# Bias loads issued by GpSimd instead of SP in an attention and feed-forward kernel on eight cores

## The chip, the cores and the metric

The kernel runs on the eight cores of one Trainium2 chip, two cores to each of the four batch entries. The metric is the device time in microseconds (us) of the slowest core. Each core has TensorE (PE in the profile; its weight loads are PEld), VectorE (DVE), ScalarE (ACT), GpSimd (POOL) and SyncE (SP), and 16 DMA engines that they share.

## The reference

For x of 4 x 2048 x 256 the block computes, on the normalised rows `xn`, an attention with 16 heads of 16 columns and a feed-forward part, and adds both to x:

```
xn     = layernorm(x)
energy = q @ k.T + bias_table[clip(i - j + 2047, 0, 498)]     # per head, q = xn @ Wq + bq, ...
att    = softmax(energy / (sqrt(256) * clip(temperature, 0.1, 10)))
attn   = concat_heads(att @ v) @ Wp + bp
ffn    = gelu(xn @ bin(w1).T + b1) @ bin(w2).T + b2           # bin(w): sign(w) times the row's mean |w|
out    = x + attn + ffn
```

The clip makes the relative bias a constant of the head except for keys more than 1549 tokens ahead of their query, so it has to be added to a few tiles of each head alone.

## The kernel before

Each core has every second token of one batch entry as its 1024 queries, in two chunks of 512, and all 2048 tokens as keys. A head with one chunk of queries is a *round*; there are 32 rounds, and round h belongs to head n = h // 2.

A round has two passes. In the first, `max_unit` (L576) multiplies queries with keys into one of three PSUM banks, and VectorE reduces each 128x512 tile to row maxima (`reduce_unit`, L1030); for four tiles in the first round of a head, where the bias varies, it adds the head's float32 bias from the tile `bias_max` in the same instruction (L1042), and it waits for that load at L1038. `take_peak` (L1047) joins the maxima. GpSimd splits the peak into two float16 parts (`split_peak`, L1258, three short instructions, L1264 to L1266), TensorE transposes them (`turn_peak`, L648), VectorE copies the rows (L1057), and SP stores them with two DMAs into the rows of `q_stack` that stand beside the head's queries (`load_peak`, L445). In the second pass `scores` (L600) multiplies keys with queries and peak in one go; for the last two pairs of key tiles in the first round of a head it adds the bias, as four small products with the float16 tile `bias_exp` (L618), behind a wait at L614. ScalarE takes exponentials of 128x1024 (L817), TensorE multiplies them with the values (`times_v`, L634), and GpSimd splits the sum into two float16 parts (`split_att`, L1231, L1168 and L1237) that TensorE adds up over the tiles (`sum_att`, L644). The feed-forward part is spread between these rounds; GpSimd has three passes for each of its 16 hidden tiles (`split_hidden`, L1268: L1274, L1168, L1278).

The order of all this is written out by hand, one letter per step, in `ORDER` (L88). `schedule` turns it into one list, and each engine walks through that list from front to back and does the steps that are its own, each behind the semaphore waits that the step needs. An engine works strictly in this order, so a step that waits holds up all that the same engine has behind it; engines run ahead of each other as far as the waits let them.

Both kinds of bias lie in DRAM, made at the start from the table. For each of the 16 heads two letters bring them in, each into one of two buffers: "%" is `load_bias` (L425: 640 KB, 128 partitions with two pieces of 2560 bytes each, into `bias_max`), "&" is `load_bias16` (L435: 256 KB, four pieces of 512 bytes in each partition, into `bias_exp`). From head 2 on each waits until the head two before has been read for the last time. Both are steps of SP (L487 to L490). SP's other steps in the list are the stack loads "#" (`load_stack`, L413: eight DMAs that put a head's rows of q and k into one of three slots of `q_stack` and `k_stack`, behind a wait for the exponentials of the head that had the slot) and `load_peak`, at the letter "T". GpSimd's are the splits named above, at "k", "d" and "h", besides some work of the start.

Around three places with such loads, and a fourth, the list has these steps, by their number in it (it has 1351):

```
step 239 bias16 of head 1, 247 bias of head 2, 248 att_split 0, 252 peak 3, 263 first use of bias_max of head 2
step 583 peak 12, 590 bias16 of head 5, 593 att_split 9, 594 turn 12, 599 first use of bias_exp of head 5
step 796 att_split 14, 800 bias16 of head 8, 804 and 807 hidden passes, 811 peak 18
step 895 bias of head 11, 897 bias16 of head 9, 905 peak 20, 909 stack load of head 11
```

Of the kernel before, what the change touches and what calls it, by code (L numbers as in the profile page):

```python
# [19 lines left out]
P = 128  # L20
# [10 lines left out]
TPC = CHUNK // P  # L31
QCHUNKS = OWN // CHUNK
# [15 lines left out]
TAB = 768  # L48
NEAR = 384
VARIED = 256  # L50
WIDE = CHUNK + P
# [10 lines left out]
UNITS = CHUNKS * TPC  # L62
SPAN = UNITS // 2
TILES = QT
# [143 lines left out]
EXP_DONE = {t: a[0] + 1 for k, a in STEPS if k == "exp" for t in a[1]}  # L208
TURNED = {a[1]: a[0] + 1 for k, a in STEPS if k == "turn"}
ALPHA_DONE = [a[0] + 1 for k, a in STEPS if k == "alpha"][0]  # L210
MAX_DONE = {a[1]: a[0] + 1 for k, a in STEPS if k == "max"}
# [18 lines left out]
def build(nc, x, wq, bq, wk, bk, wv, bv, wp, bp, tab, temperature, w1t, b1, w2t, b2, out):  # L230
    with ExitStack() as ctx:
        def sb(name, shape, dt=F32):
            return ctx.enter_context(nc.sbuf_tensor(name, shape, dt))

        def sem(name):
            return ctx.enter_context(nc.semaphore(name))

        bias32_dram = nc.dram_tensor("bias32_dram", [HEADS, 2, TAB], F32).ap()
        bias16_dram = nc.dram_tensor("bias16_dram", [HEADS, 4, NEAR], F16).ap()
# [63 lines left out]
        bias_max = sb("bias_max", [P, 2, 2, WIDE])  # L303
        bias_exp = sb("bias_exp", [P, 2, 4, 2 * P], F16)
# [25 lines left out]
        bias16 = room[0:HEADS, 4 * TAB:4 * TAB + 2 * NEAR].bitcast(F16).rearrange("h (o a w) -> h o a w", o=2, a=2)  # L330
# [15 lines left out]
        bias_made, bias_stored, bias16_stored = sem("bias_made"), sem("bias_stored"), sem("bias16_stored")  # L346
# [8 lines left out]
        bias_loaded = [sem(f"bias_loaded{s}") for s in range(2)]  # L355
        bias16_loaded = [sem(f"bias16_loaded{s}") for s in range(2)]
        unit_ready, unit_done = sem("unit_ready"), sem("unit_done")
        peak_ok, peak_split = sem("peak_ok"), sem("peak_split")
        peak_loaded = [sem(f"peak_loaded{s}") for s in range(2)]
        ring_ready, ring_taken = sem("ring_ready"), sem("ring_taken")  # L360
# [24 lines left out]
        def _(sp):  # L385
# [9 lines left out]
            def load_first(i):  # L395

                what, c = EARLY[i]
                sp.wait_ge(part_ok, i + 1)
                tokens = slice(c * CHUNK, (c + 1) * CHUNK)
                for half in range(2) if what == "q" else (c // QCHUNKS,):  # L400
                    cols = slice((c % QCHUNKS) * CHUNK, (c % QCHUNKS + 1) * CHUNK)
                    dst, part = (q_stack[:, 0, cols], q_part) if what == "q" else (k_stack[:, 0, cols], k_part)
                    load_rows(dst, HALF * half, part[0:HDIM, 0, :, tokens], HIGH_AT[what], first_loaded[FIRST_OF[i]])
# [18 lines left out]
                        load_rows(dst, HALF * half, part[ch:ch + HDIM, j, :, tokens],  # L422
                                  HIGH_AT["q" if part is q_part else "k"], stack_loaded[slot])

            def load_bias(n):  # L425

                if n == 0:
                    sp.wait_ge(bias_stored, 16)
                elif n >= 2:
                    sp.wait_ge(unit_done, MAX_DONE[QCHUNKS * UNITS * (n - 2) + 2 * TPC + 3])  # L430
                near = bias32_dram[n]
                sp.dma_start(bias_max[:, n % 2], bass.AP(tensor=near.tensor, offset=near.offset,
                                                         ap=[[1, P], [TAB, 2], [1, WIDE]])).then_inc(bias_loaded[n % 2], 16)

            def load_bias16(n):  # L435

                if n == 0:
                    sp.wait_ge(bias16_stored, 16)
                elif n >= 2:
                    sp.wait_ge(ring_taken, EXP_DONE[TILES * QCHUNKS * (n - 2) + TILES - 1])  # L440
                near = bias16_dram[n]
                sp.dma_start(bias_exp[:, n % 2], bass.AP(tensor=near.tensor, offset=near.offset, ap=[
                    [1, P], [NEAR, 4], [1, 2 * P]])).then_inc(bias16_loaded[n % 2], 16)

            def load_peak(h):  # L445

                n, c = head_round(h)
                sp.wait_ge(unit_done, TURNED[h])
                for half in range(2):
                    rows = slice(HALF * half + SROWS, HALF * half + MROWS)  # L450
                    dst = q_stack[rows, n % SLOTS, c * CHUNK:(c + 1) * CHUNK].rearrange("a (t p) -> a t p", p=P)
                    sp.dma_start(dst, peak_rows[:, h % 2, :]).then_inc(peak_loaded[h % 2], 16)
# [3 lines left out]
            def store_bias():  # L456
                sp.wait_ge(bias_made, 1)
                sp.dma_start(bias32_dram, bias32).then_inc(bias_stored, 16)

            def store_bias16():  # L460
                sp.wait_ge(bias_made, 2)
                sp.dma_start(bias16_dram.rearrange("h (o a) w -> h o a w", o=2), bias16).then_inc(bias16_stored, 16)

            def load_all_rows():

                sp.wait_ge(part_ok, len(EARLY))
                sp.dma_start(bv_col[:, :], bv.rearrange("(k p) -> p k", p=P),
                             allow_slow_non_contiguous=True).then_inc(rows_loaded, 16)
                sp.dma_start(b2_row[:, :], row_on_all(b2)).then_inc(rows_loaded, 16)
                sp.dma_start(wproj[:], weight(wp)).then_inc(rows_loaded, 16)  # L470
                sp.dma_start(bp_row, row_on_all(bp)).then_inc(rows_loaded, 16)
                sp.dma_start(b1_col[:, :], b1.rearrange("(m p) -> p m", p=P),
                             allow_slow_non_contiguous=True).then_inc(rows_loaded, 16)

            sp.wait_ge(consts_ok, CONSTS)
            for kind, args in STEPS:
                if kind == "load_first":
                    load_first(*args)
                elif kind == "store_bias":
                    store_bias(*args)  # L480
                elif kind == "store_bias16":
                    store_bias16(*args)
                elif kind == "load_rows":
                    load_all_rows()
                elif kind == "stack":
                    load_stack(*args)
                elif kind == "bias":  # L487
                    load_bias(*args)
                elif kind == "bias16":
                    load_bias16(*args)  # L490
                elif kind == "turn":
                    load_peak(args[1])

# [663 lines left out]
        def _(pool):  # L1157
            count = [0]

            def link(ins):  # L1160

                count[0] += 1
                ins.then_inc(pool_step, 1)
                pool.wait_ge(pool_step, count[0])
# [29 lines left out]
            def ones_beside_v():  # L1194
                pool.memset(v_ones[:, :, :, HDIM:VCOLS], 1.0).then_inc(v_ones_ok, 1)
                pool.wait_ge(v_ones_ok, 1)

            near, rest = bias32[:, :, 0:VARIED], tab_in
# [22 lines left out]
            def low_early(i):  # L1221
                what, c = EARLY[i]
                pool.wait_ge(high_ok, i + 1)
                low_part(i, what, c, 0)
# [6 lines left out]
            def split_att(h):  # L1231
# [4 lines left out]
                link(convert(att_parts[:, 0, :], att))  # L1236
                pool.tensor_tensor(att_parts[:, 1, :], att, att_parts[:, 0, :], ALU.subtract).then_inc(att_split, 1)  # L1237

            def sum_magnitudes(which):

                pool.wait_ge(signs_ok, 2 * which + 2)
                raw, tiles = ((w1_raw, KT), (w2_raw, HT))[which]
                while tiles > 1:
                    tiles //= 2
                    ins = pool.tensor_tensor(raw[:, 0:tiles, :], raw[:, 0:tiles, :], raw[:, tiles:2 * tiles, :], ALU.add)
                    if tiles > 1:
                        link(ins)
                ins.then_inc(sums_ok, 1)
# [48 lines left out]
            for kind, args in STEPS:  # L1297
                if kind == "low_early":
                    low_early(*args)
                elif kind == "scale_bias":  # L1300
                    scale_bias(*args)
                elif kind == "split_bias":
                    split_bias(*args)
                elif kind == "ones_beside_v":
                    ones_beside_v(*args)
                elif kind == "peak":
                    split_peak(*args)
                elif kind == "att_split" and args[0] < ROUNDS - 1:
                    split_att(*args)
                elif kind == "magnitudes":  # L1310
                    sum_magnitudes(*args)
                elif kind == "late" and args[-1] == 1:
                    parts_late(*args[:-1])
                elif kind == "alpha":
                    widen_bv()
                elif kind == "scales":
                    scale_signs()
                elif kind == "split":
                    split_hidden(*args)
                elif kind == "base":  # L1320
                    add_base(*args)
# [41 lines left out]
```

## Time and profile before

| | us |
|---|---|
| three runs, device time | 434.84, 436.98, 437.55 |
| median | 436.98 |
| the profiled execution, device time | 436.26 |
| its span on the slowest core (core 4) | 434.4 |
| spans of the eight cores | 427.9 to 434.4 |

The span is the time from the first to the last instruction of a core; the device time holds 1.9 us more around it. The rows below are of core 4. Times are us unless marked ns; a line number is that of the kernel before; "x16" counts instructions. An arrow in a tile's name points from what is written to what is read ("bias_exp<-bias_dram" is a load from DRAM), and a bracket at the end of a timeline row gives the idle time ahead of it and what ended it. SPq is SP's sequencer, which issues DMAs.

### The profile page before, as it was taken

The numbers are of one execution on the slowest core, as the hardware profiler recorded it, in microseconds if no ns is written. First come the engines' busy times: TensorE is split into PE (matmuls) and PEld (weight loads), VectorE is DVE, ScalarE is ACT, GpSimd is POOL, SyncE is SP. The second block draws the span as 40 slices with busy tenths as digits, with TensorE's granted clock in tenths as the row PEclk, the third lists the DMA queues.
The fourth block names the chain that finished last, engine by engine and source line by source line (L and its number), as shares of the span: only waits on it lengthen the run. The fifth ranks groups of instructions, "written<-read, shape, count | busy, mean of one in ns | idle before, by whom it ended". The sixth has DMA issues, their size and how long they took to land.

```text
span 434.4 us, 8410 instructions; the slowest of 8 cores (427.9 to 434.4 us)
## 1 busy us (share of the span) xinstructions
PE 403.1 (93%) x2955; PEld 138.1 (32%) x2955; DVE 375.6 (86%) x813; ACT 355.3 (82%) x390; POOL 197.2 (45%) x259
## 2 busy tenths in 40 slices
PE   2674989999999999999999999979999999999996
PEld 2331642222324222233342322222343322322334
DVE  4982898999997999999989999968989999999623
ACT  1771687799987999997779999978878899999970
POOL 8435111537224977754024849729221582242220
PEclk9997898999999999999999999999999999999999
DMA  6257221063714107042523121382312024220002
GB/s 197 82 126 186 69 43 31 3 111 70 173 27 78 47 1 157 2 72 30 110 61 72 28 29 35 47 152 36 98 26 38 1 40 103 80 51 2 3 1 97
DMA packets 26370, 28.39 MB, mean 65 GB/s; under 512 B 5092, under 2 KB 19048, under 8 KB 26328
## 3 DMA queue, kind: packets, MB, share of 16 engines
q1 hardware_dynamic: 24832, 25.72, 28.0%
q10 hardware_dynamic: 1496, 2.13, 1.8%
q8 instruction: 23, 0.38, 0.4%
q14 instruction: 19, 0.16, 0.1%
HBM read 20.23 MB, written 1.20 MB: 49 GB/s over the span
## 4 chain that ended last, share of the span: by engine, by line
PE 72%; DVE 13%; ACT 4%; DMA 4%; issue 3%; POOL 1%; SPq 1%; ACTq 0%; POOLq 0%; DVEq 0%
PE ps L634 24%; PE ps L589 18%; PE ps L610 11%; DVE peaks L1045 8%; DMA k_stack<-k_part 3%; PE ps L540 3%; ACT exps L817 3%; PE ps L566 3%; PE ps L618 3%; PE ps L698 2%; PE ps L719 2%; PE ps L644 2%; PE ps L699 2%; PE ps L682 1%; PE ps L683 1%
## 5 line engine op out<-in xcount | busy, mean ns | idle before, releaser
L1045 DVE TENSOR_REDUCE peaks<-ps 128x1 f32<-128x512 f32 x448 | 281.4, 684 | 24.8 <-PE ps L589 22.4
L817 ACT ACTIVATE exps<-ps,exp_scale 128x1024 f32<-128x1024 f32 x256 | 270.5, 1114 | 19.9 <-PE ps L610 13.1
L589 PE MATMUL ps<-k_stack,q_stack 48*128 48x512 f16 x512 | 136.4, 388 | 10.5 <-DMA k_stack<-k_part 7.6
L634 PE MATMUL ps<-exps,v_ones 128*32 128x512 f32 x1024 | 137.6, 610 | 0.3 <-ACT exps L817 0.2
L610 PE MATMUL ps<-q_stack,k_stack 50*128 50x512 f16 x512 | 112.0, 383 | 1.3 <-ACT exps L817 1.2
L589 PEld LDWEIGHTS ps<-k_stack,q_stack 48*128 48x128 f16 x512 | 36.6, 93 | 130.6 <-DVE peaks L1045 87.8
L1168 POOL TENSOR_TENSOR early<-early,zero_col 128x512 f16<-128x512 f32 x31 | 32.2, 1038 | 54.6 <-DVE x_in L1069 32.4
L1264 POOL TENSOR_SCALAR peak_rest<-peak 128x4 f32<-128x4 f32 x32 | 7.1, 221 | 96.6 <-DVE peak L1050 85.3
L1042 DVE CUSTOM_DVE_ANT_0 ps<-ps,bias_max 128x512 f32<-128x512 f32 x64 | 42.8, 713 | 1.8 <-PE ps L589 1.4
L1237 POOL TENSOR_TENSOR early<-early 128x512 f16<-128x512 f32 x31 | 35.9, 1158 | 2.4
L610 PEld LDWEIGHTS ps<-q_stack,k_stack 50*128 50x128 f16 x512 | 26.1, 94 | 34.0 <-ACT exps L817 24.6
L634 PEld LDWEIGHTS ps<-exps,v_ones 128*32 128x32 f32 x1024 | 20.5, 108 | 40.6 <-issue 35.9
L1218 POOL TENSOR_TENSOR k_part<-qk_val,k_part 128x512 f16<-128x512 f32 x8 | 9.2, 1155 | 27.2 <-ACT k_part L788 18.8
L827 ACT ACTIVATE early<-ps 128x512 f32<-128x512 f32 (+1 forms) x32 | 19.1, 598 | 1.8 <-PE ps L634 1.2
L1274 POOL TENSOR_TENSOR early<-early,hid_inverse 128x512 f32<-128x512 f32 x16 | 16.6, 1038 | 6.2 <-ACT early L858 6.1
L1278 POOL TENSOR_TENSOR hid_parts<-early,hid_parts 128x512 f16<-128x512 f32 x16 | 18.5, 1157 | 0.6
L1168 POOL TENSOR_TENSOR hid_parts<-early,zero_col 128x512 f16<-128x512 f32 x16 | 16.6, 1039 | 1.0
L618 PE MATMUL ps<-bias_exp,flip 128*128 128x128 f16 (+1 forms) x128 | 16.1, 248 | 0.2 <-DMA bias_exp<-bias_dram 0.2
L698 PE MATMUL ps<-sign,hid_parts 128*128 128x256 bf16 x64 | 15.0, 274 | 0.0
L699 PE MATMUL ps<-sign,hid_parts 128*128 128x256 bf16 x64 | 14.8, 272 | 0.0
L644 PEld LDWEIGHTS ps<-fold,early 128*128 128x128 f16 x256 | 9.0, 96 | 15.4 <-DVE peaks L1045 11.7
L805 ACT ACTIVATE v_ones<-ps 128x512 f32<-128x512 f32 x8 | 4.5, 590 | 11.0 <-PE ps L566 11.0
(149 smaller groups left out, 401.6 us busy)
## 6 DMA issues: line engine op xcount, KB each, us to landing
bias_max<-bias_dram SPq DMA_DIRECT2D x16, 640.0 KB, 5.3
bias_exp<-bias_dram SPq DMA_DIRECT2D x16, 256.0 KB, 5.1
x_in<-in_x SPq DMA_DIRECT2D x4, 512.0 KB, 9.3
q_stack<-q_part SPq DMA_DIRECT2D x30, 64.0 KB, 2.4
k_stack<-k_part SPq DMA_DIRECT2D x30, 64.0 KB, 2.3
k_stack<-k_part SPq DMA_DIRECT2D x34, 32.0 KB, 2.0
q_stack<-q_part SPq DMA_DIRECT2D x34, 32.0 KB, 2.1
hid_parts<-in_w1t ACTq DMA_DIRECT2D x1, 1024.0 KB, 5.9
```

Source lines behind the costliest of these rows:

```text
L589: pe.matmul(ps[:, max_slot(place), :], q_stack[rows, n % SLOTS, queries], k_stack[rows, n % SLOTS, pair * CHUNK:(pair + 1) * CHUNK], start ...
L610: last = pe.matmul(ps[:, bank + half, :], k_stack[rows, n % SLOTS, i * P:(i + 1) * P], q_stack[rows, n % SLOTS, c * CHUNK:(c + 1) * CHUNK] ...
L618: last = pe.matmul(ps[:, bank + half, 0:width], flip16[:, :], bias_exp[:, n % 2, 2 * half + part, 2 * P - width:2 * P], start=False, stop= ...
L634: last = pe.matmul(ps[g * VCOLS:(g + 1) * VCOLS, ATT_BANK, :], v_ones[:, key_tile, n, :], exps[:, tile % RING, :], start=quad == 0, stop=q ...
L698: pe.matmul(dst, hid_high[:, m, cols], sign2[:, m, :], start=m == 0, stop=False)
L699: last = pe.matmul(dst, hid_low[:, m, cols], sign2[:, m, :], start=False, stop=m == HT - 1)
L817: act.activation(exps[:, at:at + len(tiles), :], ps[:, bank:bank + len(tiles), :], ACT.Exp, scale=exp_scale[:, 0:1]).then_inc(ring_taken, 1)
L827: act.activation(to, ps[:, ATT_BANK, :], ACT.Copy).then_inc(att_copied, 1)
L1042: dve.tensor_tensor_reduce(out=src, in0=src, in1=near, scale=1.0, scalar=-3.0e38, op0=ALU.add, op1=ALU.max, accum_out=into).then_inc(unit_ ...
L1045: dve.tensor_reduce(into, src, AX.X, ALU.max).then_inc(unit_done, 1)
L1168: return pool.tensor_tensor(to, what, zero_col[:, 0:1].to_broadcast([P, what.shape[1]]), ALU.add)
L1237: pool.tensor_tensor(att_parts[:, 1, :], att, att_parts[:, 0, :], ALU.subtract).then_inc(att_split, 1)
```

## The change

`load_bias` and `load_bias16` move from SP's program to GpSimd's with their waits, their semaphores and their places in the list; the word `sp` becomes `pool` in them, and nothing else differs.

```diff
@@ SP's program
-            def load_bias(n):
-
-                if n == 0:
-                    sp.wait_ge(bias_stored, 16)
-                elif n >= 2:
-                    sp.wait_ge(unit_done, MAX_DONE[QCHUNKS * UNITS * (n - 2) + 2 * TPC + 3])
-                near = bias32_dram[n]
-                sp.dma_start(bias_max[:, n % 2], bass.AP(tensor=near.tensor, offset=near.offset,
-                                                         ap=[[1, P], [TAB, 2], [1, WIDE]])).then_inc(bias_loaded[n % 2], 16)
-
-            def load_bias16(n):
...
-                elif kind == "bias":
-                    load_bias(*args)
-                elif kind == "bias16":
-                    load_bias16(*args)
@@ GpSimd's program
+            def load_bias(n):
+
+                if n == 0:
+                    pool.wait_ge(bias_stored, 16)
+                elif n >= 2:
+                    pool.wait_ge(unit_done, MAX_DONE[QCHUNKS * UNITS * (n - 2) + 2 * TPC + 3])
+                near = bias32_dram[n]
+                pool.dma_start(bias_max[:, n % 2], bass.AP(tensor=near.tensor, offset=near.offset,
+                                                         ap=[[1, P], [TAB, 2], [1, WIDE]])).then_inc(bias_loaded[n % 2], 16)
+
+            def load_bias16(n):
+
+                if n == 0:
+                    pool.wait_ge(bias16_stored, 16)
+                elif n >= 2:
+                    pool.wait_ge(ring_taken, EXP_DONE[TILES * QCHUNKS * (n - 2) + TILES - 1])
+                near = bias16_dram[n]
+                pool.dma_start(bias_exp[:, n % 2], bass.AP(tensor=near.tensor, offset=near.offset, ap=[
+                    [1, P], [NEAR, 4], [1, 2 * P]])).then_inc(bias16_loaded[n % 2], 16)
...
+                elif kind == "bias":
+                    load_bias(*args)
+                elif kind == "bias16":
+                    load_bias16(*args)
```

## Rows read from the trace of the kernel before

**Rows 1.** The page, part 1: busy us, share of the span, instructions
```profile
PE 403.1 (93%) x2955; PEld 138.1 (32%) x2955; DVE 375.6 (86%) x813; ACT 355.3 (82%) x390; POOL 197.2 (45%) x259
```

**Rows 2.** The page, part 4: the chain that ended last, by engine
```profile
PE 72%; DVE 13%; ACT 4%; DMA 4%; issue 3%; POOL 1%; SPq 1%; ACTq 0%; POOLq 0%; DVEq 0%
```

**Rows 3.** The waits: who for whom, us in total, times, longest
```profile
PEld ps L589 <- DVE peaks L1045: 87.8, 158, 1.4
...
PE ps L589 <- DMA k_stack<-k_part: 7.6, 2, 5.0
...
PEld ps L618 <- DMA bias_exp<-bias_dram: 0.7, 1, 0.7
```

**Rows 4.** The tile bias_max: instructions with ns min/median/max; landing
```profile
L432 SPq DMA_DIRECT2D bias_max<-bias_dram x16: 365/437/588, 36.3 to 371.0; - x16
...
DMA to landing us min/median/max: 4.0/5.3/8.2
```

**Rows 5.** The tile bias_exp: the same
```profile
L442 SPq DMA_DIRECT2D bias_exp<-bias_dram x16: 359/397/1338, 28.5 to 387.3; - x16
...
DMA to landing us min/median/max: 3.2/5.1/9.1
```

**Rows 6.** GpSimd's groups by line: busy us, mean ns of one, idle before
```profile
L1237 POOL TENSOR_TENSOR early<-early 128x512 f16<-128x512 f32 x31 | 35.9, 1158 | 2.4
...
L1252 POOL TENSOR_TENSOR sign<-sign,hid_scale 128x2048 bf16<-128x2048 bf16 x1 | 3.6, 3602 | 5.9 <-DVE hid_inverse L1097 5.9
```

**Rows 7.** Timeline of SP: start us, us, engine, line, out<-in
```profile
86.25 0.51 SPq L432 DMA_DIRECT2D bias_max<-bias_dram  x1
...
183.54 0.40 SPq L442 DMA_DIRECT2D bias_exp<-bias_dram  x1
...
278.18 0.47 SPq L442 DMA_DIRECT2D bias_exp<-bias_dram  x1
```

**Rows 8.** Timeline of GpSimd, around the three places and at 280 us
```profile
86.17 1.15 POOL L1218 TENSOR_TENSOR q_part<-qk_val,q_part 128x512 f16<-128x512 f32 x1 [1.10 <-ACT q_part L788]
...
189.80 0.20 POOL L1266 TENSOR_TENSOR peak_parts<-peak_rest,peak_parts 128x4 f16<-128x4 f32 x1
...
252.49 1.16 POOL L1237 TENSOR_TENSOR early<-early 128x512 f16<-128x512 f32 x1
...
255.85 0.22 POOL L1264 TENSOR_SCALAR peak_rest<-peak 128x4 f32<-128x4 f32 x1
...
256.41 0.20 POOL L1266 TENSOR_TENSOR peak_parts<-peak_rest,peak_parts 128x4 f16<-128x4 f32 x1
...
279.37 1.04 POOL L1168 TENSOR_TENSOR hid_parts<-early,zero_col 128x512 f16<-128x512 f32 x1
283.02 0.22 POOL L1264 TENSOR_SCALAR peak_rest<-peak 128x4 f32<-128x4 f32 x1 [2.62 <-issue]
```

**Rows 9.** Timeline of all engines: the first readers
```profile
93.37 0.70 DVE L1042 CUSTOM_DVE_ANT_0 ps<-ps,bias_max 128x512 f32<-128x512 f32 x1
...
191.32 0.40 PE L618 MATMUL ps<-bias_exp,flip 128*128 128x128 f16 x4
...
256.81 0.22 PE L651 MATMUL ps<-ident,peak_parts 128*8 128x128 f16 x1
...
287.37 0.40 PE L618 MATMUL ps<-bias_exp,flip 128*128 128x128 f16 x4 [0.24 <-DMA bias_exp<-bias_dram]
...
290.32 0.39 PE L589 MATMUL ps<-k_stack,q_stack 48*128 48x512 f16 x1 [2.55 <-DMA k_stack<-k_part]
```

**Rows 10.** The chain in order of time: two landings of stacked rows
```profile
33.65 7.28 DMA k_stack<-k_part
...
285.20 5.07 DMA k_stack<-k_part
```

**Rows 11.** The page, part 6: DMA issues, KB each, us to landing
```profile
k_stack<-k_part SPq DMA_DIRECT2D x30, 64.0 KB, 2.3
...
hid_parts<-in_w2t ACTq DMA_DIRECT2D x1, 1024.0 KB, 7.9
```

More of the change, by code:

```diff
@@ L423, in load_stack @@
                                   HIGH_AT["q" if part is q_part else "k"], stack_loaded[slot])
-            def load_bias(n):
-                if n == 0:
-                    sp.wait_ge(bias_stored, 16)
-                elif n >= 2:
-                    sp.wait_ge(unit_done, MAX_DONE[QCHUNKS * UNITS * (n - 2) + 2 * TPC + 3])
-                near = bias32_dram[n]
-                sp.dma_start(bias_max[:, n % 2], bass.AP(tensor=near.tensor, offset=near.offset,
-                                                         ap=[[1, P], [TAB, 2], [1, WIDE]])).then_inc(bias_loaded[n % 2], 16)
-            def load_bias16(n):
[L437 to L443, printed above, removed]
             def load_peak(h):
```

## The prediction, made before the changed kernel was run

> **What bounds the kernel now.** I read the busy times first. TensorE is busy for 93% of the span and VectorE for 86%, while GpSimd works for 45% of it [rows 1]. The chain that ended last says the same from the other side: 72% of it is TensorE, 13% VectorE, 4% DMA and only 1% GpSimd [rows 2]. So neither GpSimd's instructions nor SP's issues limit anything as a mass; they matter where one of them is late for TensorE or VectorE. The list of waits shows how little that is now: TensorE's matmuls stand 7.6 us, at two places, for the head rows in k_stack, and its weight loads 0.7 us, once, for a bias_exp. The long line there, 87.8 us in 158 waits of the weight loads on VectorE's maxima, is the ordinary hand-over of PSUM banks, 0.56 us at a time [rows 3]. No wait of VectorE for bias_max stands in it. In short, every bias load of the kernel before comes in time, one of them only just.
>
> **What the change removes.** SP issues 32 DMAs less, 16 of each kind, at a median of 0.44 us (bias_max) and 0.40 us (bias_exp) [rows 4, 5], some 13 us of SP's time. SP also no longer stands in the waits ahead of them. I value both at nothing: what follows in SP's list are loads of stacked rows, which wait for the exponentials of earlier heads, and loads of peaks, which wait for VectorE; the waits of TensorE name no load of peaks, and the stack loads only at the two places above. Those two are taken up under the rivals.
>
> **What it adds.** The same 32 DMAs are now GpSimd's, with the same waits, at the same places of the list. Each costs GpSimd a time g in which it does nothing else, and each is issued when GpSimd, not SP, comes to it. The trace has no DMA issued by GpSimd, so g is bounded by neighbours: from below by SP's issue of 0.40 us, from above by GpSimd's longest pass of the loop's set-up, 3.60 us [rows 5, 6]. I take 1.1 us, near its usual pass over 128x512 (1.16 us) [rows 6], because an issue is one GpSimd instruction over 128 partitions like that one. It can't be below nothing, since GpSimd does none of this work today. The rest of a load, from the end of the issue to the landing, I take over from SP's loads: 5.1 less 0.4 is 4.7 us for bias_exp, 5.3 less 0.4 is 4.9 us for bias_max [rows 4, 5]. GpSimd gets no new standing time from the waits: the events that they name lie 30 steps of the list and more ahead of the load, but for one (16 steps), and GpSimd comes to that one late. What counts is how far ahead of the first use GpSimd gets to each load. I went through the 32 places one by one; four loads at three places make the sum.
>
> *Place one, bias_exp of head 5.* In the list it stands behind the split of peak 12 and nine steps ahead of its first reader. SP ran ahead of the list here and issued it at 183.54 us [rows 7]. GpSimd can't: its last instruction of peak 12 starts at 189.80 us and takes 0.20 [rows 8], so it is free at 190.00. With 1.1 and 4.7 us the load lands at 195.8 us, while TensorE read the tile at 191.32 us [rows 9]. TensorE works strictly in order, so it stands 4.5 us, and VectorE and ScalarE run dry behind it. Ends: 0.4 us of issue and the shortest landing (3.2 in all) give 1.9 us; 3.6 us and the longest landing (9.1) give 11.0 us.
>
> *Place two, bias_exp of head 1 and bias_max of head 2.* SP issued the second at 86.25 us; VectorE read it at 93.37 us [rows 7, 9]. GpSimd is busy until 87.32 us (86.17 and 1.15) [rows 8] and issues the bias_exp first: 87.3, twice 1.1, and 4.9 make 94.4 us, 1.0 us late. Both go through one queue with the bias_exp in front; with bias_max's longest landing, 8.2 us in place of 5.3, it would be 3.9 us late. I take 2.0. The lower end is no wait at all (0.4 us each and the shortest landing, 4.0).
>
> *Place three, peak 18.* The bias_exp of head 8 has room for itself but not for what follows. GpSimd's pass ends at 253.65 us (252.49 and 1.16), then come two passes of the hidden layer that fill the time up to peak 18, which starts at 255.85 and ends at 256.61 (256.41 and 0.20); TensorE transposes it at 256.81 us [rows 8, 9]. There is 0.2 us of slack and some 0.1 us of gap, so 1.1 us of issue becomes 0.8 us of standing (0.1 to 3.3 us).
>
> *The other 28 loads* cost nothing at this g: either GpSimd stands idle behind them, or what it does next is read later. The tightest is the pair bias_max of head 11 and bias_exp of head 9: GpSimd is free at 280.41 us (279.37 and 1.04) and its next instruction starts at 283.02 us [rows 8], so 2.6 us of room takes 2.2 us. If the cover goes, at g of 3.6 us, that pair alone pushes peak 20 by 4.6 us. Its bias_exp would land at 287.3 us, just when TensorE reads it (287.37), and then TensorE stands until 290.32 us for a stack load anyway [rows 9].
>
> **The sum.** 4.5, 2.0 and 0.8 are 7.3 us. After a stand TensorE finds banks that VectorE has meanwhile freed, and saves a few of its waits of 0.56 us; I give back 1.0 us for the three places. That leaves 6.3 us on the profiled execution's own 436.26 us, 442.6 us. The median of the runs is 0.7 us above that execution, so I predict 443.0 us.
>
> **Rivals.**
> *A, the loads land quickly (24%).* If issue and landing together take about 3.2 us, the shortest bias_exp landing [rows 5], place one costs 1.9 us, place two nothing, place three 0.1: 438 to 440 us, within 1%. For it: few transfers run beside that load, since SP's stack loads come earlier. Against it: the median of sixteen is 5.1 us.
> Beside A stands a price of the Trainium skill's, "DMA: Bandwidth & Descriptors", section "Anatomy of one DMA — SWDGE (gpsimd) path": it fits a DMA of GpSimd's by 2.0 us and its bytes at 436 GB/s, an estimate of 2.6 us for 256 KB. By that place one is 1.3 us, place two is nothing, and the whole comes to some 438 us. The trace speaks against it so far as it can: all sixteen landings of SP's loads lie above 2.6 us [rows 5].
> *B, GpSimd pays for every row of a transfer (20%).* A bias_exp has four pieces in each partition, and if GpSimd works them off singly, g is near the upper bound. Then place one is 7.0 us (190.0, 3.6, 4.7, less 191.3), place two 6.0, place three 3.3 and peak 20 up to 4.6 us: 21 us, 457 us; half way, at g of 2.3 us, some 449. It decides once g exceeds the 1.3 us which each of the pair at 280 us has.
> *C, faster by the second queue (6%).* On SP's queue the stack loads stand behind bias loads: the one at 285.20 us took 5.07 us to land, the one at 33.65 us 7.28, against a median of 2.3 [rows 10, 11]. If with a queue of their own both land in 2.3 us, TensorE's 7.6 us of standing for them go [rows 3], and with A's 2.0 us of loss the time is near 431 us. It decides if place one stays under 3 us. Against it: the early one also competes with the 1 MB of the feed-forward part's second weight [rows 11], and the late one now meets the bias loads issued at 280 us instead of 278 [rows 7, 8].
> Of that queue the Trainium skill, same page, section "Issuing engines are not separate DMA queues", says that DMAs of all issuing engines run on the same 16 DMA engines, so that a second issuer saves only issue time. By that C is worth nothing.
>
> **How the numbers follow.** My forecast, place one at 3 to 6 us and g up to 2, has 50% and 440 to 448 us by itself. What a measurement here can tell from no change is about 1%, 4.4 us, so faster means under 432.6 and slower over 441.4 us. C gives faster 6%. A gives 24% to the same, and the low end of the forecast 4%: 28%. The rest of the forecast and B are slower: 66%. The range, 437.5 to 456 us, takes in A and most of B; what is left out is C and the end of B.
>
> **What would show it.** In the profile after, the issue rows of bias_max and bias_exp must carry GpSimd's name, and the bias_exp of head 5 must start within half a microsecond of the end of peak 12's split. TensorE should show a wait of 3 to 6 us for a bias_exp near 191 us, VectorE one of 0 to 4 us for a bias_max near 94 us, and the transpose of peak 18 one for GpSimd near 257 us. The gap that GpSimd's rows leave around an issue is g. If the wait for bias_exp is under 2 us, place one was mis-sized and A holds; if GpSimd's gaps exceed 2 us and waits for it appear at many peaks, it is B; if the two waits for k_stack shrink together, it is C.

## The result and the profile after

The changed kernel takes 448.74 us (median of four runs, 446.94 to 449.82), the kernel before 437.26 beside it: a ratio of 1.0277 (95% interval 1.0218 to 1.0336), 11.5 us slower. The forecast was 443.0, some 6 us slower. The sign was right, about half of the size was missing. Times here are medians of all executions of a kernel; in some executions one half of the chip ran at a lower clock and took longer, and the ratios leave these out, so that a ratio and two medians need not agree.

The rows of after are those of its slowest core, core 3, in an execution of 448.66 us; its span is 446.7 us. Lines up to GpSimd's part stand 24 lower than before, so `max_unit`'s matmul, the first reader of k_stack, is L565 (was L589), the one with bias_exp L594 (L618), the transpose of a peak L627 (L651), VectorE's maxima L1021 (L1045); the two loads are L1222 (bias_max) and L1232 (bias_exp). First the page: the busy times, a queue of part 3, the chain by engine of part 4.

```profile
PE 408.9 (92%) x2955; PEld 139.0 (31%) x2955; DVE 377.5 (85%) x813; ACT 355.9 (80%) x390; POOL 221.8 (50%) x291
...
q0 software_dynamic: 3584, 14.68, 11.9%
...
PE 72%; DVE 10%; DMA 5%; ACT 4%; issue 4%; SPq 2%; POOL 1%; ACTq 0%; POOLq 0%; DVEq 0%
```

GpSimd has 32 instructions more and 24.6 us more of work than in [rows 1]: 0.77 us for each issue. Its share of the chain is still 1% [rows 2]. TensorE is busy for 5.8 us longer with the same 2955 matmuls (6.5 us against core 3 of the kernel before, 402.4), so it ran them more slowly; this comes up again below. The two tiles show the same 0.8 us issue by issue, and the landings:

```profile
L1222 POOL DMA_DIRECT2D bias_max<-bias_dram x16: 704/774/781, 39.8 to 378.5; - x16
...
DMA to landing us min/median/max: 4.2/5.0/8.7
```

and for bias_exp:

```profile
L1232 POOL DMA_DIRECT2D bias_exp<-bias_dram x16: 747/816/959, 31.3 to 397.0; - x16
...
DMA to landing us min/median/max: 3.7/3.9/7.6
```

The landings, 5.0 and 3.9 us, are by the medians no longer than SP's 5.3 and 5.1 [rows 4, 5]. So a single load is not slower on GpSimd. The waits (us in total, times, longest) tell who was late:

```profile
PEld ps L565 <- DVE peaks L1021: 87.6, 156, 1.7
...
DVE peaks L1021 <- PE ps L565: 31.3, 35, 5.1
...
PE ps L565 <- DMA k_stack<-k_part: 8.3, 3, 3.9
...
PE ps L594 <- DMA bias_exp<-bias_dram: 4.4, 2, 2.4
```

Against [rows 3], TensorE's matmuls now stand for a bias_exp, twice and for 4.4 us; before there was one such wait, of 0.7 us for the weight loads and 0.24 for the matmul [rows 3, 9]. They stand for k_stack three times instead of twice. The hand-over of banks, 87.6 us, is as it was. No row of VectorE names bias_max.

Where the time goes can be read from the starts of VectorE's reductions into `peak` (`take_peak`), one for each round. On core 3 those of peaks 12 and 13 start at 191.25 and 210.82 us, before at 190.25 and 204.58, so they lie 5.24 us further apart. The same for all eight cores of the profiled executions, against the median of the cores before, in us:

| from peak to peak | least | median | most |
|---|---|---|---|
| 12 to 13 | 3.88 | 5.25 | 5.34 |
| 18 to 20 | 0.77 | 0.78 | 0.80 |
| 20 to 22 | 5.06 | 5.63 | 7.58 |

From peak 13 to 18 and from 22 to the last, 31, every core agrees with the kernel before to 0.1 us. The three medians make 11.7 us, about the whole loss. So nearly all is in two places.

**At 192 us**, the timeline (GpSimd, then TensorE):

```profile
192.11 0.20 POOL L1262 TENSOR_TENSOR peak_parts<-peak_rest,peak_parts 128x4 f16<-128x4 f32 x1
192.32 0.82 POOL L1232 DMA_DIRECT2D bias_exp<-bias_dram  x1
...
196.10 0.61 PE L594 MATMUL ps<-bias_exp,flip 128*128 128x128 f16 x4 [2.40 <-DMA bias_exp<-bias_dram]
```

The load of head 5 starts 0.01 us after the split of peak 12, TensorE begins 3.78 us later and has stood 2.40 us. The same stretch in windows of 4 us (the window and its length; busy us and count of PE, PEld, DVE, ACT and POOL; then the granted clock, DMA share and GB/s):

```profile
189.00:193.00 4.00, 4.00 (x38) 1.14 (x35) 3.96 (x10) 3.83 (x5) 1.29 (x4) 1.00 0.38 74
193.00:197.00 4.00, 1.60 (x10) 0.59 (x11) 1.52 (x4) 1.37 (x2) 3.85 (x5) 0.84 0.32 79
197.00:201.00 4.00, 4.00 (x20) 0.76 (x16) 2.58 (x4) 2.98 (x3) 3.54 (x4) 0.50 0.23 58
201.00:205.00 4.00, 4.00 (x28) 0.96 (x28) 2.53 (x5) 2.52 (x3) 0.00 (x0) 0.80 0.00 0
```

After the stand the granted clock is 0.50 for a window, the lower of TensorE's two levels, 1.2 GHz, and 0.80 in the next. TensorE is busy all the time there but does 20 and 28 matmuls where the full windows have 38. At half and four fifths of the speed, 4 us twice lose 2.0 and 0.8 us. By this estimate the stand of 2.4 us costs 5.2, and the peaks of this core lie 5.24 us further apart.

**At 290 us** three bias loads meet the load of stack 11 (timeline: GpSimd's issues, SP's first and last of eight, then TensorE and VectorE):

```profile
289.03 0.78 POOL L1222 DMA_DIRECT2D bias_max<-bias_dram  x1 [0.30 <-POOL hid_parts L1144]
289.81 0.76 POOL L1232 DMA_DIRECT2D bias_exp<-bias_dram  x1
292.05 0.77 POOL L1222 DMA_DIRECT2D bias_max<-bias_dram  x1
...
289.05 0.63 SPq L392 DMA_DIRECT2D q_stack<-q_part  x1
...
293.46 0.58 SPq L393 DMA_DIRECT2D k_stack<-k_part  x1
...
297.44 0.40 PE L594 MATMUL ps<-bias_exp,flip 128*128 128x128 f16 x4 [1.98 <-DMA bias_exp<-bias_dram]
301.00 0.60 PE L565 MATMUL ps<-k_stack,q_stack 48*128 48x512 f16 x1 [3.16 <-DMA k_stack<-k_part]
301.64 0.69 DVE L1021 TENSOR_REDUCE peaks<-ps 128x1 f32<-128x512 f32 x1 [5.08 <-PE ps L565]
```

Before, SP's one list kept these apart: the pair bias_max 11 and bias_exp 9 some three us ahead of the stack (its second at 278.18 [rows 7]), bias_max 12 only behind the stack. Now GpSimd issues all three while SP issues the eight transfers of the stack. The DMA view of that stretch (KB each, median us from issue to landing) shows what becomes of them:

```profile
bias_max<-bias_dram POOLq DMA_DIRECT2D x2, 640.0 KB, 7.2
bias_exp<-bias_dram POOLq DMA_DIRECT2D x1, 256.0 KB, 7.6
q_stack<-q_part SPq DMA_DIRECT2D x2, 64.0 KB, 4.9
k_stack<-k_part SPq DMA_DIRECT2D x2, 64.0 KB, 6.8
...
k_stack<-k_part SPq DMA_DIRECT2D x2, 32.0 KB, 7.0
```

1536 KB of bias move beside 384 KB of the stack; k_stack takes 6.8 to 7.0 us where the median of all 64 KB loads of it was 2.3 [rows 11]. TensorE stands twice, VectorE 5.08 us, and the clock falls again (windows of the same form):

```profile
296.00:301.00 5.00, 0.40 (x5) 0.23 (x5) 0.56 (x1) 1.11 (x1) 0.00 (x0) 0.72 0.66 180
301.00:306.00 5.00, 5.00 (x20) 1.04 (x20) 2.65 (x5) 2.12 (x2) 0.82 (x4) 0.50 0.00 0
306.00:311.00 5.00, 5.00 (x34) 1.19 (x31) 3.30 (x7) 3.81 (x5) 4.61 (x6) 0.76 0.23 49
```

### The profile page after: what moved, and what is told of

Read it like the earlier page. It is cut to its first block, busy times and chain, and to the rows that moved or that the text cites. A ratio compares the mean times of both kernels' runs of the same rounds, so it can differ in the third digit from the quotient of the medians.

```text
span 446.7 us, 8416 instructions; the slowest of 8 cores (440.0 to 446.7 us)
## 1 busy us (share of the span) xinstructions
PE 408.9 (92%) x2955; PEld 139.0 (31%) x2955; DVE 377.5 (85%) x813; ACT 355.9 (80%) x390; POOL 221.8 (50%) x291
## 4 chain that ended last, share of the span: by engine, by line
PE 72%; DVE 10%; DMA 5%; ACT 4%; issue 4%; SPq 2%; POOL 1%; ACTq 0%; POOLq 0%; DVEq 0%
PE ps L610 24%; PE ps L565 18%; PE ps L586 11%; DVE peaks L1021 5%; DMA k_stack<-k_part 4%; PE ps L594 3%; PE ps L516 3%; PE ps L542 3%; ACT exps L793 2%; PE ps L674 2%; PE ps L695 2%; PE ps L620 2%; PE ps L675 2%; PE ps L658 1%; SPq L392 1%
## 5 line engine op out<-in xcount | busy, mean ns | idle before, releaser
L1021 DVE TENSOR_REDUCE peaks<-ps 128x1 f32<-128x512 f32 x448 | 281.5, 683 | 33.6 <-PE ps L565 31.3
L565 PE MATMUL ps<-k_stack,q_stack 48*128 48x512 f16 x512 | 138.0, 393 | 9.9 <-DMA k_stack<-k_part 8.3
L586 PE MATMUL ps<-q_stack,k_stack 50*128 50x512 f16 x512 | 113.3, 389 | 1.3 <-ACT exps L793 1.2
L565 PEld LDWEIGHTS ps<-k_stack,q_stack 48*128 48x128 f16 x512 | 36.6, 94 | 130.8 <-DVE peaks L1021 87.6
L594 PE MATMUL ps<-bias_exp,flip 128*128 128x128 f16 (+1 forms) x128 | 17.2, 260 | 4.4 <-DMA bias_exp<-bias_dram 4.4
L594 PEld LDWEIGHTS ps<-bias_exp,flip 128*128 128x128 f16 x128 | 8.9, 100 | 18.0 <-issue 12.1
L620 PEld LDWEIGHTS ps<-fold,early 128*128 128x128 f16 x256 | 9.0, 96 | 15.3 <-DVE peaks L1021 11.7
```

Of the source, the lines that this page charges most:

```text
L565: pe.matmul(ps[:, max_slot(place), :], q_stack[rows, n % SLOTS, queries], k_stack[rows, n % SLOTS, pair * CHUNK:(pair + 1) * CHUNK], start ...
L586: last = pe.matmul(ps[:, bank + half, :], k_stack[rows, n % SLOTS, i * P:(i + 1) * P], q_stack[rows, n % SLOTS, c * CHUNK:(c + 1) * CHUNK] ...
L594: last = pe.matmul(ps[:, bank + half, 0:width], flip16[:, :], bias_exp[:, n % 2, 2 * half + part, 2 * P - width:2 * P], start=False, stop= ...
L1021: dve.tensor_reduce(into, src, AX.X, ALU.max).then_inc(unit_done, 1)
```

## The experiments

The loads that go back to SP stand at their places of the list, with semaphores of their own. In kernels with `ON_SP` the matmul that reads k_stack first is L599, the one with bias_exp L629. The pattern of the edit, in each engine's loop, with the set `ON_SP` that the next lines give:

```diff
 # SP's loop
+                elif kind == "bias" and (kind, args[0]) in ON_SP:
+                    load_bias(*args)
+                elif kind == "bias16" and (kind, args[0]) in ON_SP:
+                    load_bias16(*args)
 # GpSimd's loop
-                elif kind == "bias":
+                elif kind == "bias" and (kind, args[0]) not in ON_SP:
                     load_bias(*args)
...
```

**Two places or the queue as a whole?** Four kernels. The first sends bias_exp 5 alone back to SP:

```diff
+ON_SP = {("bias16", 5)}
```

> The kernel after, with the bias_exp of head 5 alone back on SP at its place; the other 31 loads stay with GpSimd. Theory (places): the kernel after loses 9 to 15 us on its cores at three places, 4 to 5 us of it where this load is late (2.5 us of standing, the rest while TensorE works at the lower clock behind it). That part goes, no wait of TensorE for bias_exp is left between 185 and 200 us, and the time falls by 4 to 5 us, from about 1.027 to 1.016 of the kernel before. Rival (GpSimd's time): the loss comes from 32 issues of 0.8 us in GpSimd's stream; one issue less changes nothing that can be measured, 1.026.

443.74 us, ratio to before 1.0127 (1.0085 to 1.0168): 5.0 us of the 11.5 come back. The second is the opposite, the kernel before with this load alone on GpSimd (`ALL` is all 32):

```diff
+ON_SP = ALL - {("bias16", 5)}
```

> The kernel before, with the bias_exp of head 5 alone moved to GpSimd; 31 loads stay with SP. Theory (places): 4 to 5 us more than before, about 1.010 to 1.012, all of it in round 13, with about 2.5 us of standing for bias_exp and a granted clock near 0.5 for some us behind it. Rival (GpSimd's time): one issue of 0.8 us costs nothing measurable, 1.000 to 1.002.

442.33 us, 1.0071 (1.0030 to 1.0111), 5.0 us by the medians and 3.1 by the ratio. Place one makes some 5 us whichever way it is tried. Two cores of this run show what they are made of. Core 4, the wait in the timeline:

```profile
191.07 0.40 PE L629 MATMUL ps<-bias_exp,flip 128*128 128x128 f16 x4 [2.54 <-DMA bias_exp<-bias_dram]
```

its windows from 189 us:

```profile
189.00:193.00 4.00, 1.93 (x16) 0.92 (x16) 1.54 (x3) 1.50 (x2) 3.84 (x5) 1.00 0.48 124
193.00:197.00 4.00, 4.00 (x34) 0.98 (x36) 3.69 (x7) 3.96 (x5) 1.80 (x2) 1.00 0.00 0
```

and the windows of core 3, which stood 2.96 us for the same load:

```profile
189.00:193.00 4.00, 2.26 (x12) 0.84 (x12) 1.14 (x2) 1.11 (x1) 3.84 (x5) 0.73 0.57 82
193.00:197.00 4.00, 4.00 (x20) 0.77 (x19) 1.81 (x4) 2.12 (x2) 1.12 (x1) 0.50 0.00 0
197.00:201.00 4.00, 4.00 (x32) 0.80 (x27) 3.33 (x7) 3.59 (x4) 0.00 (x0) 0.92 0.00 0
```

On core 4 the clock stayed at 1.00 and the next window holds 34 matmuls; on core 3 it fell to 0.50 and the window holds 20. From peak 12 to 13 core 4 lost 2.55 us, the seven other cores, which stood 2.49 to 3.95 us and on all of which the clock fell, 3.94 to 6.68. The stand alone is worth about 2.5 us, with the lower clock behind it about 5.

The third sends the three loads at stack 11 back to SP, the fourth all four:

```diff
+ON_SP = {("bias", 11), ("bias16", 9), ("bias", 12)}
...
+ON_SP = {("bias16", 5), ("bias", 11), ("bias16", 9), ("bias", 12)}
```

> The kernel after, with bias_max of heads 11 and 12 and bias_exp of head 9 back on SP. Theory (places): these three meet the stack load of head 11; the 2 to 8 us that the cores lose between rounds 21 and 23 go, round 22 starts no later against the kernel before than round 21 does, and the ratio falls from 1.027 to about 1.014. Rival (GpSimd's time): three issues less, 1.024.

> The kernel after, with the four loads of the two places back on SP and 28 still issued by GpSimd. Theory (places): what is left is 0.6 us at peak 18, so 1.000 to 1.004. Rival (GpSimd's time, or the second queue as such): 28 of 32 issues are still there, so at least 1.020.

Three: 442.89 us, 1.0099 (1.0057 to 1.0142), 5.9 us come back. Four: 437.83 us, 1.0003 (0.9965 to 1.0041). With 28 loads still on GpSimd nothing is lost that shows in the time; between peaks 18 and 20 the 0.8 us stay on every core. So neither GpSimd's time, but for these 0.8 us, nor the second queue as such costs anything: four loads at two places make the rest of the loss.

**Which of the three loads at stack 11?** Each part on SP by itself:

```diff
+ON_SP = {("bias", 12)}
...
+ON_SP = {("bias", 11), ("bias16", 9)}
```

> The changed kernel, but with the one load of bias_max for head 12 back on SyncE at its place of the list, so that it again starts behind the whole load of stack 11. Where the loss at stack 11 comes from bias_max 12 breaking in among the eight transfers of the stack (theory A), nearly all of the 5 us that the run with three loads on SyncE saved comes back here: 442.5 to 444.5 us. Where it comes from the lateness of the pair (bias_max 11 and bias_exp 9), which GpSimd issues together with the stack instead of three us ahead of it (theory B), nothing comes back: 447.5 to 449.5 us. Where the bytes of all three share the blame (theory C), 445 to 447 us.

> The changed kernel, but with the pair bias_max 11 and bias_exp 9 back on SyncE, and bias_max 12 still on GpSimd. Theory A (bias_max 12 among the stack's transfers): still about 447.5 to 449.5 us. Theory B (the lateness of the pair): 442.5 to 444.5 us. Theory C (all three share it): 444 to 446.5 us.

447.08 us, 1.0226 (1.0169 to 1.0283), and 447.79 us, 1.0236 (1.0177 to 1.0295). None of the three theories holds: each part gives back almost nothing. Against the run with all three on SP (442.89), the pair alone costs 4.2 us, bias_max 12 alone 4.9, both 5.9. They don't add up: one is enough.

**Late, or beside a stack?** If lateness were the cause, earlier places in the list would cure it. Five letters moved in the changed kernel, and the same in the kernel before:

```diff
-mPamXmmHhmmHkmmmhhPmmXh%hSXTmXmmPmdmXX
+mPamXmmHhmmHkmmmhhPmmXh%&hSXTmXmmPmdmXX
...
-mhkamXXmP&S#dT&XmmXmmXmmXhPmXmmXPmmXhmPmaX
+mhkamXXmPS#dT&XmmXmmXmmXhPmXmmXPmmXhmPmaX
...
-mmXmPTmXXmmPaSdXmmHmmHmm#PmmXSXmmPb
+mmXmPTmXXmmPaSdXmmHmmHmm#%&PmmXSXmmPb
...
-mPmdhhmXhmP%S&mXmmXmPkmma#XXmPTm%XmdmXPmmX
+mPmdhhmXhmPSmXmmXmPkmma#XXmPTmXmdmXPmmX
...
```

> The changed kernel, all 32 loads on GpSimd, with five letters of the list moved: bias_exp 5 from behind the split of peak 12 to beside bias_max 7, bias_exp 8 from ahead of peak 18 to beside bias_max 10, bias_max 11 and bias_exp 9 to right behind stack 10, bias_max 12 from among stack 11 to behind bias_exp 11. If the loss is all a matter of where GpSimd reaches these loads, and not of the queue that they use, the whole of it goes: 434 to 439 us, no jump of the maxima in round 13 and none between rounds 21 and 23. If the software queue or GpSimd's 0.8 us for each issue cost something of their own, 440 us or more stay.

> The kernel before, all 32 loads on SyncE, with the same five letters moved as in the run with the letters moved on GpSimd. If TensorE's stand of 2.55 us for the key stack at 290 us comes from the pair of bias loads just ahead of that stack's transfers, it goes and takes the low clock behind it along: 432 to 435 us. If the stand comes from the eight issues of the stack one behind the other on SyncE, nothing changes: 436 to 438.5 us. Beside the run on GpSimd it also shows what the queue alone is worth once no load is late: a difference within 1 us says nothing, over 3 us that GpSimd's issues cost time even then.

On GpSimd 440.36 us, 1.0062 (1.0028 to 1.0095): the loss was cut from 11.5 to 3.0 us, but the forecast of a full cure fell; the time is where the rival had it by which the queue or the issues cost something of their own. On SP 436.97 us, 0.9995 (0.9973 to 1.0016): the stand at stack 11 falls to a median of 0.61 us over the cores, from 0.90, and nothing is gained by it. The trace of the first shows another reason. Core 4, timeline at stack 10, beside which the pair now stands (GpSimd, SP's last two of the stack, TensorE):

```profile
261.52 0.78 POOL L1222 DMA_DIRECT2D bias_max<-bias_dram  x1
262.30 0.77 POOL L1232 DMA_DIRECT2D bias_exp<-bias_dram  x1
...
261.92 0.60 SPq L392 DMA_DIRECT2D k_stack<-k_part  x1
262.56 0.59 SPq L393 DMA_DIRECT2D k_stack<-k_part  x1
...
268.82 0.39 PE L565 MATMUL ps<-k_stack,q_stack 48*128 48x512 f16 x1 [2.98 <-DMA k_stack<-k_part]
```

The loads are not late for anybody, and TensorE stands 2.98 us for k_stack (at least 1.69 us on every core) at a place where no core of the kernel before stood for it. The DMA view of this stretch, for k_stack:

```profile
k_stack<-k_part SPq DMA_DIRECT2D x2, 64.0 KB, 3.5
...
k_stack<-k_part SPq DMA_DIRECT2D x2, 32.0 KB, 4.1
```

and that of the kernel before, core 4, for the same stack:

```profile
k_stack<-k_part SPq DMA_DIRECT2D x2, 64.0 KB, 2.3
...
k_stack<-k_part SPq DMA_DIRECT2D x2, 32.0 KB, 2.0
```

The medians mix two kinds: the two k_stack transfers issued ahead of the bias loads landed in 2.3 and 2.0 us as before, the two issued behind the first of them in 4.6 and 6.2 us.

So the new theory: a bias load in flight on another queue beside a stack's transfers makes the stack land late, and TensorE waits for the stack. Three runs on it: all 32 loads on GpSimd but the letters clear of every stack; the kernel before with bias_max 12 alone on GpSimd; and the same load on ScalarE's queue (the last two lines, against the run before it).

```diff
-mPkmmXmPamXXmmPTSXmXmmPmhmXXmPdmmXmP
+mPk&mmXmPamXXmmPTSXmXmmPmhmXXmPdmmXmP
...
-mXmhmkXPhmXmmPammXhXmPmmXmHmmHTmXmh
+mXmhmk%&XPhmXmmPammXhXmPmmXmHmmHTmXmh
...
+ON_SP = ALL - {("bias", 12)}
...
-                pool.dma_start(bias_max[:, n % 2], bass.AP(tensor=near.tensor, offset=near.offset,
+                act.dma_start(bias_max[:, n % 2], bass.AP(tensor=near.tensor, offset=near.offset,
```

> The changed kernel, all 32 loads on GpSimd, with the same five letters at other places, all clear of a stack load: bias_exp 5 right behind the split of peak 11, bias_exp 8 behind that of peak 17, bias_max 11 and bias_exp 9 behind that of peak 19 (between stacks 10 and 11, where the run before put them beside stack 10), bias_max 12 behind bias_exp 11. Theory now: a load on GpSimd's queue that is in flight beside a stack's eight transfers makes TensorE wait for the stack, early or late makes no difference. Then the new stand of 1.7 to 3.0 us at stack 10 goes, as well as that at stack 11: 436 to 438.5 us. If GpSimd's time for the issues, or the software queue wherever it is used, is what the run with the letters at stack 10 lost, it stays at 439.5 to 442 us.

> The kernel before, with only the load of bias_max for head 12 on GpSimd, so that its bytes move beside stack 11 instead of behind it; its first reader comes far later, so it can't be late. If a load beside a stack costs by itself: TensorE stands about 4 to 5 us for k_stack at that place (2.55 before), and with the low clock behind it 2.5 to 5 us are lost: 440 to 442 us. If what costs is only a load that comes late, nothing is lost: 436.5 to 438 us.

> The kernel before, with only the load of bias_max for head 12 issued by ScalarE, on ScalarE's queue, at the same place of the list. If any second queue beside the stack costs, because the bytes share the DMA engines: as with GpSimd, 440 to 442 us. If it is GpSimd's software queue with its larger packets that pushes the stack back: 436.5 to 438.5 us.

Clear of the stacks: 436.57 us, 0.9987 (0.9957 to 1.0017), with all 32 loads on GpSimd no loss is left that shows in the time, and no price of the queue's own. bias_max 12 alone on GpSimd: 440.18 us, 1.0056 (1.0026 to 1.0087). On ScalarE: 441.79 us, 1.0138 (1.0086 to 1.0191). So it needs no software queue, as the page calls that of GpSimd (q0); ScalarE's queue, of the hardware kind like SP's, does it too. Core 3 in the timeline of the kernel before:

```profile
289.48 0.39 PE L589 MATMUL ps<-k_stack,q_stack 48*128 48x512 f16 x1 [0.70 <-DMA k_stack<-k_part]
```

with bias_max 12 on GpSimd, the issue and the wait:

```profile
286.61 0.93 POOL L1258 DMA_DIRECT2D bias_max<-bias_dram  x1
...
292.51 0.60 PE L599 MATMUL ps<-k_stack,q_stack 48*128 48x512 f16 x1 [2.23 <-DMA k_stack<-k_part]
```

and with it on ScalarE:

```profile
285.24 0.38 ACTq L887 DMA_DIRECT2D bias_max<-bias_dram  x1
...
293.64 0.39 PE L599 MATMUL ps<-k_stack,q_stack 48*128 48x512 f16 x1 [4.17 <-DMA k_stack<-k_part]
```

The last k_stack transfer of the stack on core 3, as the chain in order of time shows it (start of the issue, us to the landing), for the three kernels in the same order:

```profile
287.40 2.03 DMA k_stack<-k_part
...
287.94 4.52 DMA k_stack<-k_part
...
287.11 6.49 DMA k_stack<-k_part
```

On this core it takes 2.5 and 4.5 us longer to land than before, over the eight cores by the medians 1.4 and 3.7 us (3.06, 4.49 and 6.78 us), and each time TensorE's matmul starts within 0.1 us of the landing.

The stand was put at 4 to 5 us for GpSimd and measured smaller, 1.9 to 3.8; the time came as expected, as the lower clock comes on top (0.50 and 0.66 in the two windows of 4 us behind core 3's stand). From peak 20 to 22 the cores lose 1.0 to 5.9 us with GpSimd (median 3.6) and 4.9 to 7.4 with ScalarE (6.6). The idle time of TensorE's matmul ahead of the first use of stack 11, over the eight cores of each profiled execution, in us:

| kernel | least | median | most |
|---|---|---|---|
| before | 0.70 | 0.90 | 2.55 |
| after | 2.37 | 3.42 | 3.78 |
| bias_max 12 on SP, the pair on GpSimd | 0.60 | 1.62 | 2.08 |
| the pair on SP, bias_max 12 on GpSimd | 1.98 | 2.42 | 3.31 |
| all clear of the stacks, on GpSimd | 0.00 | 0.60 | 0.94 |
| before, bias_max 12 on GpSimd | 1.90 | 2.58 | 3.80 |
| before, bias_max 12 on ScalarE | 3.53 | 4.53 | 5.34 |

In the third line seven of the cores also stood 0.45 to 2.01 us for the bias_exp of the pair, shortly before, and in the second line five of them 0.70 to 2.76 us. So the pair's harm is in part its own lateness; for bias_max 12, and for the pair beside stack 10, the stack's late landing is shown by itself.

Last, the one place that only a second engine can reach, between stacks 10 and 11 (SP is idle there and would run ahead), for the pair alone:

```diff
+ON_SP = ALL - {("bias", 11), ("bias16", 9)}
...
-mXmhmkXPhmXmmPammXhXmPmmXmHmmHTmXmh
+mXmhmk%&XPhmXmmPammXhXmPmmXmHmmHTmXmh
...
```

> The kernel before, with only bias_max 11 and bias_exp 9 on GpSimd, right behind the split of peak 19, between stacks 10 and 11 (SyncE can't issue them there without a wait: it is idle between the two stacks and would start them right behind stack 10). The 30 other loads stay on SyncE. In the run with all loads clear of the stacks TensorE's stand at stack 11 fell to 0.2 to 0.9 us, which gave 0.2 to 3.5 us there, and 0.5 and 0.8 us were lost at peaks 12 and 18 to loads that here don't move. If the give-back is real it is left alone: 434.5 to 436.5 us, 0.2 to 0.6 per cent under before. If the stand's end is not what held the rounds behind it: 436.5 to 438 us.

436.61 us, 0.9994 (0.9971 to 1.0017). The stand at stack 11 fell to a median of 0.42 us, half a microsecond less than before, and that is too little to be seen in the time. No version beats the kernel before by more than the noise.

## Why the prediction missed

*What failed* is the step "the other 28 loads cost nothing at this g", and in it "TensorE stands until 290.32 us for a stack load anyway". It priced the pair at 280 us by GpSimd's time and by the readers of the pair, and took the stand for the stack as given. But the stand grows when bias loads run beside the stack. The missing term is 5.9 us by the run with three loads on SP, and 5.6 by the time from peak 20 to 22. Part of it is the pair's lateness: the prediction let its bias_exp land 5.8 us after the start of its issue, and beside the stack it took 7.6. bias_max 12, one of the loads that cause it, was among the 28 because its own reader comes 106 steps later; it harms another's reader. The sentence against rival C, that the late stack "now meets the bias loads issued at 280", had the mechanism, but only as a reason why nothing would be gained. The view that it was drawn from misled as well: core 4 stood 2.55 us there [rows 9], the median of the eight cores was 0.90.

*Place one* was right in place and, by luck, near in size, 4.5 against some 5 us, for two errors offset each other. Issue and landing took 3.78 us instead of 5.8 (g 0.82 for 1.1, and a quicker landing than SP's median), so the stand was 2.4 us. The other half is the lower clock after it, which the prediction did not have.

*The give-back of 1.0 us* does not show: the hand-over of banks stands at 87.6 us against 87.8, and from peak 12 to 13 core 3 lost 5.24 us for a stand of 2.40, core 4 of the run with bias_exp 5 alone on GpSimd, where the clock stayed, 2.55 us for one of 2.54.

*Place two*, 2.0 us, shows no wait for bias_max. *Place three*, 0.8 us, came to 0.6 at peak 18 itself:

```profile
264.79 0.20 POOL L1262 TENSOR_TENSOR peak_parts<-peak_rest,peak_parts 128x4 f16<-128x4 f32 x1
...
265.13 0.22 PE L627 MATMUL ps<-ident,peak_parts 128*8 128x128 f16 x1 [0.60 <-DVE peaks L1021]
```

In this timeline of the changed kernel TensorE idles 0.60 us ahead of the transpose of peak 18. The row names VectorE, but GpSimd's split ended at 264.99, 0.14 us before the transpose, and the transpose reads it. From peak 18 to 20 all eight cores lose 0.77 to 0.80 us, so this term was right in size. In the time it can't be told from nothing: the run with four loads on SP still has it, at 1.0003.

*Rival A* named a landing near the truth, 3.2 against 3.78 us, and yet a time some 10 us too low, since it has neither the clock nor the stack. The estimate beside it, from the Trainium skill's "DMA: Bandwidth & Descriptors", section "Anatomy of one DMA — SWDGE (gpsimd) path", was 2.6 us; the shortest of the sixteen landings is 3.7 us, so the trace does not agree. *Rival B* is out: g is 0.70 to 0.96 us for every load. *Rival C* went the other way: the second queue made the wait for k_stack longer. The Trainium skill, same page, section "Issuing engines are not separate DMA queues", says that DMAs of all issuers run on the same 16 engines and interleave. The runs with bias_max 12 on GpSimd and on ScalarE agree: a stand of 2.58 and 4.53 us against 0.90.

What stays open: why one of the loads at stack 11 does nearly as much harm as three, and why ScalarE's does more than GpSimd's. On core 3 ScalarE issued 1.2 us after the stack's first k_stack transfer and GpSimd 1.8, so it may be the place in time and not the queue; that was not tried. Part of it lies ahead of the load: with ScalarE the first two k_stack transfers of the stack, issued before bias_max 12, took 5.1 to 6.3 us to land on four cores, with GpSimd 2.0 to 2.9 on all. What makes the transfers land late, the bytes of the bias load or the way in which the queues take turns, no run separates.

## What to carry to other kernels

One engine's DMA list is also an order of transfers: a big load in it waits behind the small ones that somebody needs next. Whoever moves the big load to another queue should ask not only whether it still comes in time, but which short, urgent transfers it will run beside; here a load with 106 steps to spare cost 3 us, and nothing at a place clear of the stacks. And a stand of TensorE of 2.5 us has to be priced at some 5 us where the clock falls behind it.

## What the runs showed of the hardware

A bias load issued by GpSimd takes 0.8 us of its time and lands by the median as soon as one of SP's or sooner (3.9 against 5.1 us for 256 KB, 5.0 against 5.3 for 640 KB). A 640 KB load on GpSimd's or ScalarE's queue, issued among SP's transfers of 32 and 64 KB, lifted the landing of the last of these from 3.06 to 4.49 and 6.78 us (medians of eight cores).

Behind stands of 2.4 to 3 us the granted clock was 0.50 over a window of 4 us and 0.80 or 0.92 in the next, but not each time: of two cores of one execution that stood 2.54 and 2.96 us for the same load, the first kept 1.00.
